# Linear attention of one layer: keys and values first in a pair, query chunks around the sum over tokens

## What was changed

Within a pair, TensorE now projects keys and values first, then query chunks 0 and 1, sums over tokens, projects query chunk 2, and then runs the output matmuls. The first matmul into a bank waits only for the copies that free that bank. The flag that frees the weights moves behind query chunk 2. ScalarE's and VectorE's steps follow the same order; two of the 20 maxima stand ahead of each key bank, one behind each of the first two query chunks, and eight at the end of the pair. The reciprocals of the pair before stand ahead of key bank 1, its scaling ahead of bank 3. TensorE's first pair is written out ahead of its loop.

```diff
--- before.py
+++ after.py
@@ -1001,7 +1001,7 @@
             @block.sync
             def _(sp):
                 def spread(q):
-                    sp.wait_ge(taken, 3 * q + 4)
+                    sp.wait_ge(taken, 3 * q + 3)
                     for h in range(2):
                         sp.dma_start(few[NT * h:NT * (h + 1), :], den[64 * h:64 * h + 1, :]).then_inc(gathered, 16)
                     sp.wait_ge(inv_s, q + 1)
@@ -1031,42 +1031,54 @@
                 pool.memset(v1[:, :, P:2 * P], 1.0).then_inc(ones_s, 1)
                 pool.sem_inc(w_used, 1)
                 pool.sem_inc(maxed, 1)
-                pool.sem_inc(taken, 1)
 
             @block.tensor
             def _(pe):
                 pe.wait_ge(ones_s, 1)
-                with pe.Fori(0, KT) as p:
+
+                def body(p, q):
+                    def queries(n):
+                        c0, wd = CHUNKS[n]
+                        for kk in range(KT):
+                            op = pe.matmul(ps[n][:, 0:wd], w[:, kk, 0], src[:, kk, c0:c0 + wd], start=(kk == 0), stop=(kk == KT - 1))
+                        op.then_inc(projected, 1)
+
                     pe.wait_ge(loaded, 48 * p + 48)
-                    pe.wait_ge(taken, 3 * p + 1)
-                    project_T(pe, ps[0:3], w[:, :, 0], src).then_inc(projected, 1)
                     for t in range(NT):
+                        if t % 2 == 0 and q is not None:
+                            pe.wait_ge(taken, 3 * q + min(max(t // 2, 1), 3))
                         for kk in range(KT):
                             op = pe.matmul(ps[3 + t // 2][0:TT, (t % 2) * 256:(t % 2) * 256 + 256],
                                            src[:, kk, t * TT:(t + 1) * TT], w[:, kk, 1:3, :],
                                            start=(kk == 0), stop=(kk == KT - 1))
                         if t % 2:
                             op.then_inc(projected, 1)
-                    pe.wait_ge(projected, 6 * p + 6)
-                    pe.sem_inc(w_used, 1)
-                    pe.wait_ge(elus, 8 * p + 8)
+                    queries(0)
+                    queries(1)
+                    pe.wait_ge(elus, 8 * p + 5)
                     for t in range(NT):
                         op = pe.matmul(ps[3][:, 0:256], k[:, t], v1[:, t], start=(t == 0), stop=(t == NT - 1))
                     op.then_inc(kv_sum, 1)
+                    queries(2)
+                    pe.wait_ge(projected, 8 * p + 8)
+                    pe.sem_inc(w_used, 1)
                     pe.wait_ge(kv_s, 2 * p + 2)
                     for n, (c0, wd) in enumerate(CHUNKS):
+                        pe.wait_ge(elus, 8 * p + 5 + n + 1)
                         pe.matmul(ps[4 + n][:, 0:wd], kv[:, 1], query[:, c0:c0 + wd], start=True, stop=True)
                         pe.matmul(ps[n][:, 0:wd], kv[:, 0], query[:, c0:c0 + wd], start=True, stop=True).then_inc(outs, 1)
+
+                pairs(pe, body)
 
             @block.scalar
             def _(act):
                 def body(p, q):
+                    for b in range(5):
+                        act.wait_ge(lows, 8 * p + b + 1)
+                        act.activation(k_low[:, 2 * b:2 * b + 2], k_low[:, 2 * b:2 * b + 2], ACT.Exp).then_inc(exps, 1)
                     for n, (c0, wd) in enumerate(CHUNKS):
-                        act.wait_ge(lows, 8 * p + n + 1)
+                        act.wait_ge(lows, 8 * p + 5 + n + 1)
                         act.activation(q_low[:, c0:c0 + wd], q_low[:, c0:c0 + wd], ACT.Exp).then_inc(exps, 1)
-                    for b in range(5):
-                        act.wait_ge(lows, 8 * p + b + 4)
-                        act.activation(k_low[:, 2 * b:2 * b + 2], k_low[:, 2 * b:2 * b + 2], ACT.Exp).then_inc(exps, 1)
 
                     for n, (c0, wd) in enumerate(CHUNKS):
                         act.wait_ge(outs, 3 * p + n + 1)
@@ -1101,34 +1113,32 @@
                             dve.tensor_tensor_reduce(masked[:, :], a1_wide[:, h], g.no_edge[:, b], 1.0, -BIG,
                                                      ALU.subtract, ALU.max, pair_max[:, b, h:h + 1]).then_inc(maxed, 1)
 
-                    most(0, 6)
-                    if q is not None:
-                        invert(q)
-                    dve.wait_ge(projected, 6 * p + 1)
-                    for n, (c0, wd) in enumerate(CHUNKS):
-                        dve.tensor_scalar(q_low[:, c0:c0 + wd], ps[n][:, 0:wd], 0.0, None, ALU.min).then_inc(lows, 1)
-
-                    for n, (c0, wd) in enumerate(CHUNKS):
-                        dve.wait_ge(exps, 8 * p + n + 1)
-                        dve.scalar_tensor_tensor(out=query[:, c0:c0 + wd], in0=ps[n][:, 0:wd], scalar=0.0, in1=q_low[:, c0:c0 + wd],
-                                                 op0=ALU.max, op1=ALU.add).then_inc(elus, 1)
                     for b in range(5):
-                        dve.wait_ge(projected, 6 * p + b + 2)
+                        most(2 * b, 2 * b + 2)
+                        if b == 1 and q is not None:
+                            invert(q)
+                        if b == 3 and q is not None:
+                            norm(q)
+                        dve.wait_ge(projected, 8 * p + b + 1)
                         kvb = ps[3 + b][0:TT, 0:512].rearrange("p (t n m) -> p t n m", t=2, n=2)
                         dve.tensor_scalar(k_low[:, 2 * b:2 * b + 2], kvb[:, :, 0], 0.0, None, ALU.min).then_inc(lows, 1)
                         dve.tensor_copy(v1[:, 2 * b:2 * b + 2, 0:P], kvb[:, :, 1])
-                        if b < 4:
-                            most(6 + 2 * b, 8 + 2 * b)
-                        if b == 1 and q is not None:
-                            norm(q)
-                        dve.wait_ge(exps, 8 * p + b + 4)
+                        dve.wait_ge(exps, 8 * p + b + 1)
                         dve.scalar_tensor_tensor(out=k[:, 2 * b:2 * b + 2], in0=kvb[:, :, 0], scalar=0.0, in1=k_low[:, 2 * b:2 * b + 2],
                                                  op0=ALU.max, op1=ALU.add).then_inc(elus, 1)
-                    most(14, 17)
-                    dve.wait_ge(kv_sum, p + 1)
-                    for n in range(2):
-                        dve.tensor_tensor(kv[:, n], ps[3][:, n * P:(n + 1) * P], g.pair_mask[:, :], ALU.mult).then_inc(kv_s, 1)
-                    most(17, n2)
+                    for n, (c0, wd) in enumerate(CHUNKS):
+                        if n == 2:
+                            dve.wait_ge(kv_sum, p + 1)
+                            for h in range(2):
+                                dve.tensor_tensor(kv[:, h], ps[3][:, h * P:(h + 1) * P], g.pair_mask[:, :], ALU.mult).then_inc(kv_s, 1)
+                        dve.wait_ge(projected, 8 * p + 5 + n + 1)
+                        dve.tensor_scalar(q_low[:, c0:c0 + wd], ps[n][:, 0:wd], 0.0, None, ALU.min).then_inc(lows, 1)
+                        if n < 2:
+                            most(10 + n, 11 + n)
+                        dve.wait_ge(exps, 8 * p + 5 + n + 1)
+                        dve.scalar_tensor_tensor(out=query[:, c0:c0 + wd], in0=ps[n][:, 0:wd], scalar=0.0, in1=q_low[:, c0:c0 + wd],
+                                                 op0=ALU.max, op1=ALU.add).then_inc(elus, 1)
+                    most(12, n2)
                     dve.wait_ge(maxed, n2 * p + n2 + 1)
                     dve.tensor_copy(g.a1_max[:, :, bass.ds(2 * p, 2)], pair_max[:, :, :]).then_inc(max_kept, 1)
                     dve.wait_ge(max_kept, p + 1)
```

## What the kernel has to compute

```python
def _L0_mix_ref(x, w_qkv, w_proj, b_proj):        # x: (1, 1250, 768)
    qkv = (x @ w_qkv).reshape(B, N, 3, H, D)
    ...
    q = jax.nn.elu(q) + 1.0
    k = jax.nn.elu(k) + 1.0
    attn = jnp.einsum('bhnd,bhmd->bhnm', q, k)
    attn = attn / jnp.sum(attn, axis=-1, keepdims=True)
    out = jnp.einsum('bhnm,bhmd->bhnd', attn, v)
    out = jnp.transpose(out, (0, 2, 1, 3)).reshape(B, N, C)
    return out @ w_proj + b_proj
# graph attention: m is the part that this stage prepares
    e = jax.nn.leaky_relu(a1[src] + a2[dst], negative_slope=NEG_SLOPE)
    m = jax.ops.segment_max(e, dst, num_segments=n)
```

## Where the time went without the edit

| what | before |
|---|---|
| time, median of 3 | 3216.16 us |
| profiled execution, its time / its span | 3220.55 us / 3218.5 us |
| busy over the span: TensorE / VectorE / ScalarE | 87% / 54% / 24% |
| one pair of the stage (491.43 to 542.28): TensorE / VectorE / ScalarE busy | 47.83 / 40.23 / 6.41 of 50.85 us |
| stage (388 to 705 us): TensorE / VectorE busy, granted clock | 288.70 / 240.20 of 317 us, 0.98 |

### Its profile

One profiled execution on the slowest core, in us unless ns is written; L12 is line 12 of the kernel. 1 busy time (PEld: TensorE's weight loads), 2 busy tenths in 40 slices (PEclk: granted clock), 3 DMA queues, 4 the chain that ended last, 5 costly groups with the idle time before them and its releaser, 6 DMA issues. The chain is left out here.

```text
span 3218.5 us, 33562 instructions
## 1 busy us (share of the span) xinstructions
PE 2814.7 (87%) x10948; PEld 1849.2 (57%) x10949; DVE 1732.6 (54%) x3011; ACT 782.6 (24%) x1372; POOL 94.7 (3%) x104
## 2 busy tenths in 40 slices
PE   6887699978788866899999979699999999895998
PEld 4555476654334344555677755466666666553665
DVE  6887477852999962810156465444354354264222
ACT  0112211100556631110011114323333333310211
POOL 0000000000000000000000000200000000000232
PEclk9999699989999977999999989799999999996999
DMA  2000212232122101100010001300000000167642
GB/s 52 0 0 26 84 45 71 61 85 63 52 63 55 47 8 26 43 1 0 24 31 16 28 0 35 115 15 19 18 10 20 18 11 5 46 173 245 160 81 48
DMA packets 96041, 152.98 MB, mean 48 GB/s; under 512 B 18891, under 2 KB 70323, under 8 KB 95317
## 3 DMA queue, kind: packets, MB, share of 16 engines
q1 hardware_dynamic: 89897, 133.40, 14.3%
q0 software_dynamic: 6048, 18.31, 2.7%
HBM read 121.80 MB, written 32.63 MB: 48 GB/s over the span
## 5 line engine op out<-in xcount | busy, mean ns | idle before, releaser
L916 PE MATMUL bank<-gat_ring,ft_one 125*128 125x418 f32 x720 | 279.6, 530 | 63.8 <-DVE gat_ring L866 63.8
L1877 PE MATMUL bank<-att_prob,att_v 125*128 125x418 f32 x720 | 306.0, 514 | 6.7 <-ACT att_raw L1928 6.7
L1978 DVE TENSOR_REDUCE att_top<-bank 125x1 f32<-125x418 f32 x360 | 201.3, 589 | 134.8 <-PE bank L1848 133.0
L916 PEld LDWEIGHTS bank<-gat_ring,ft_one 125*128 125x128 f32 x720 | 130.7, 191 | 210.8 <-DVE gat_ring L866 105.8
L1920 ACT ACTIVATE att_prob<-bank 125x418 f32<-125x418 f32 x360 | 160.6, 522 | 367.7 <-PE bank L1866 367.4
L260 PE MATMUL bank<-y_mem,hot_dst 125*125 x1125 | 215.9, 345 | 35.9 <-DVE y_mem L208 33.1
L260 PEld LDWEIGHTS bank<-y_mem,hot_dst 125*125 x1125 | 153.8, 137 | 97.1 <-issue 56.5
L208 DVE TENSOR_SCALAR y_mem<-node_ids,edge_cols 125x1250 f16 x375 | 203.8, 543 | 0.0
L1101 DVE CUSTOM_DVE_ANT_0 counts_T<-a_wide,no_edge 125x1250 bf16<-125x1250 f32 x120 | 174.9, 1458 | 31.6 <-DVE pair_max L1101 14.6
L829 ACT ACTIVATE gat_ring<-gat_ring,a_cols 125x1250 f32<-125x1250 f32 x120 | 159.3, 1335 | 126.1 <-DVE gat_ring L861 125.3
L861 DVE SCALAR_TENSOR_TENSOR gat_ring<-v_wide,a_shift,u_wide 125x1250 f32<-125x1250 f32 x120 | 180.4, 1505 | 9.2 <-DMA v_wide<-uv_rows_dram 9.2
(11 more groups left out here) (390 smaller groups left out, 3958.7 us busy)
## 6 DMA issues: line engine op xcount, KB each, us to landing
moe_w<-in_L_ffn_w_dram SPq DMA_DIRECT2D x16, 1152.0 KB, 13.5
counts_T<-in_L_mix_w_qkv_dram SPq DMA_DIRECT2D x18, 384.0 KB, 4.5
mix_w<-in_L_mix_W_qkv_dram SPq DMA_DIRECT2D x18, 384.0 KB, 3.4
att_w<-in_L_ffn_qkv_w_dram SPq DMA_DIRECT2D x18, 384.0 KB, 4.2
a_wide<-a_rows_dram SPq DMA_DIRECT2D x12, 546.9 KB
u_wide<-uv_rows_dram SPq DMA_DIRECT2D x12, 546.9 KB
v_wide<-uv_rows_dram SPq DMA_DIRECT2D x12, 546.9 KB
counts_dram<-counts_T SPq DMA_DIRECT2D x1, 5468.8 KB
```

Source lines behind the costliest of these rows:

```text
L916: op = pe.matmul(ps[3 * h + n][:, 0:w], ft_one[:, h, j], ring[:, i % SLOTS, c0:c0 + w], start=(j == 0), stop=(j == NT - 1))
L1877: op = pe.matmul(ps[n][:, 0:wd], v[r % 2][:, j, h:h + 2], prob[:, i % 2, c0:c0 + wd], start=(j == 0), stop=(j == NT - 1))
L1978: dve.tensor_reduce(top[:, t, n:n + 1], bank[0:TT, 0:wd], AX_X, ALU.max).then_inc(side_free, 1)
```

## A guess before measuring

The prediction took TensorE to set the pace in this stage. Gaps closed, late load and longer tail summed as -17.1 + 10 + 7 = about 0, so 3216 us, 8 times in 10 between 3209 and 3224.

## Measured

Run time stayed within half a per cent, up by 0.24%.

| what | before | after |
|---|---|---|
| time, median of 19 runs each | 3215.75 us | 3222.71 us |
| ratio to before, 95% interval | | 1.0024 (1.0016 to 1.0031) |
| profiled execution, its time / its span | 3220.55 / 3218.5 us | 3222.71 / 3220.6 us |
| busy over the span: TensorE / VectorE / ScalarE | 87% / 54% / 24% | 87% / 54% / 24% |
| first matmul of the stage to the scaling of its last pair | 387.06 to 705.08: 318.02 us | 387.09 to 710.80: 323.71 us |

The kernel became 7.0 us slower (3215.75 x 0.0024 is 7.7). The two spans differ by only 2.1 us, because the one profiled execution of before spent 2513.4 us behind the stage and that of after 2509.8 us, in code that is the same (1.4 us of that is the issuing of the next stage's first six loads, 4.45 us long before and 3.06 us after; why is open). The stage itself is 5.7 us longer, and that is what has to be explained.

A forecast was written before the change was run, and what follows sets the result against it.

The forecast's parts named there:

- a loss of over 0.2%: Whole kernel: the slower outcome, given chance 0.25, against 0.59 for within 0.2% and 0.16 for faster.
- the new order closes three gaps: TensorE's idle times before query projection, sum over tokens and output matmuls in each pair all vanish: 17.1 us removed.
- the late load: Start of the next pair: weights requested only after the third query chunk, 2.0 us of new TensorE idle, five times, 10 us.
- landings at the worst seen: Slow case: weight loads land as late as 7.4 us in each pair; 2 us more per pair, 3226 us.
- a VectorE that misses its margin: Slow case: VectorE overruns its 1 us of margin by as much as late loads would; 2 us more per pair, 3226 us.
- the tail: End of the last pair: reciprocal waits for eight maxima, with 6.63 us of transfers and the multiply behind; 7 us longer.
- VectorE needs about 40 us: From the third query chunk to the next fifth key bank, VectorE needs about 40 us, TensorE about 41: just enough.

## Looking back

### Why the prediction was right or wrong

The main cause of the outcome: the change lets the next pair's weights be requested only behind the third query chunk, too late to land in time. With the key and value weights alone requested earlier, the kernel took 0.9966 of the time before instead of 1.0024, 18.6 us less; some 2.3 us of this belong to the first pair, whose keys then no longer wait for the query weights. The second cause is the end of the stage: eight maxima ahead of the last reciprocal. With that reciprocal alone moved forward, the ratio was 1.0003, 6.8 us less (3 to 10 by the intervals). With both it was 0.9935. The new order of TensorE's work is itself a gain; these two costs turn it into a loss.

The prediction was 3216 us, no change; 3222.7 us was measured, a loss of 0.24%. The time lies inside the range given (3209 to 3224), but a loss of over 0.2% had only a chance of 0.25.

- That the new order closes three gaps, 17.1 us: right. The gaps of 1.01 (on the output banks), 1.42 and 0.58 us are gone; at the start of a pair TensorE now waits for the weights instead, which is the next point. Two things that the sum did not have nearly cancel, by luck: a new gap of 0.38 us before the output matmuls (TensorE waits for its own last chunk) gives back 2.2 us in six pairs, and without its gaps a pair takes 47.53 us (50.92 less 3.01 and 0.38) instead of 47.84 us (50.85 less 1.01, 1.42 and 0.58), 1.9 us less in six: closing a gap gave a little more than its bracket says.
- That the late load costs 2.0 us of idle time five times, 10 us, since only 4.4 us of output matmuls hide it: this is the step that failed. The mechanism was right, the price too low: 16.4 us in the profiled execution, 13.1 us of idle time and 3.3 us of lowered clock.
  - Idle time: from the end of query chunk 2 to the first key matmul took 7.0 to 7.9 us in the five pairs, not 6.4, and 6.7 to 7.6 us of that lie behind the first issue. TensorE stood 2.23 to 3.04 us each time. (The terms that the prediction names, 4.5 us for a landing and 1.1 us for the issues, give 5.6; it does not say what the other 0.8 us are.)
  - Clock, put at nothing: a gap is not worth only its length. In two of the five pairs the clock was at 0.50 to 0.53 for the 3 us behind it, and keys and values took 27.8 us instead of 26.16: 3.3 us together. Another execution with the same pairs, but an earlier last reciprocal, had a lowered clock in all five, up to 28.96 us each. With the old order and only a late release, four of five pairs showed it and the kernel took 1.0051 of the time before. The prediction named landings at the worst seen, or a VectorE that misses its margin, as the ways to the slow side; the fall came at ordinary landings (median 4.4 us after, 4.5 before).
- That the tail is 7 us longer: right for the scaling. It starts 18.91 us behind the last output matmul instead of 12.14, 6.8 us, and the run that moved the reciprocal gave 12.14 again. The next stage's first matmul came 5.3 us later by the same measure (23.96 us instead of 18.67).
- That VectorE needs about 40 us from the third chunk to the next fifth key bank, just enough: right. With the weights early, TensorE then waited 0.23 to 0.59 us for that bank and a pair took 48.5 us.

The sum by the traces of one execution each: -17.1 us for the gaps, +2.2 for the new one, -1.9 for the shorter pairs, +13.1 for the loads, +3.3 for the clock, -0.8 for the first pair (whose slow start cost 2.7 us over 12.88 before and 1.9 us over 26.1 after), +6.8 for the end: 5.6 us. The stage grew by 5.7 us. What stays open is why one gap of 2.26 us lowers the clock and another of 3.04 us does not.

The Trainium skill, page "TensorE: Matmul & The Clock Gate", section "HAM oscillation — how this bites in real kernels", describes waits for a transfer between bursts of matmuls that send the clock to half rate, so that the next burst starts cold. The traces here agree in part: the clock was at 0.50 and 0.53 behind two of five such waits in one execution and lowered behind all five in another, but at 1.00 behind the other three, one of them 3.04 us long; the page describes longer waits, and a fall at every one.

### What to carry to other kernels

When a step is moved later in a loop, look at the flag it raises: with a single weight buffer, the last reader sets when the next load may start, and here that cost about as much as the closed gaps gave (16.4 us against 17.1 us by the traces). Split the flag by what is first needed (keys and values here); a second buffer was not tried. And check the last turn of the loop by itself: work put behind the loop's last result is covered in every turn but the final one.

### What was not expected of the hardware

Gaps on TensorE as short as 1.96 to 2.26 us were followed by a granted clock of about 0.5 to 0.6 over the next 3 us, while gaps of 2.23, 2.53 and 3.04 us were not; gaps of 1.01 us never were, in the five later pairs of the profiled execution before. One such fall cost 1.65 to 2.80 us in the keys and values (27.81 to 28.96 us against 26.16 us behind a gap without a fall).
